# Group 0 of a transformer block rebuilt: fp32 q, k, v, rotation in PSUM, mean square from x^T, group 1 rotated between its steps

**Profiler page.** How to read it: one execution, slowest core, us unless ns; L and a number is a source line. 1 busy time by engine, 2 the same in 40 slices (tenths; PEclk the granted TensorE clock), 3 DMA queues, 4 the chain that set the end, 5 groups by cost and what they waited for, 6 DMA issues and landing times.

```text
span 121.7 us, 2393 instructions
## 1 busy us (share of the span) xinstructions
PE 104.9 (86%) x768; PEld 100.5 (83%) x768; DVE 86.7 (71%) x207; ACT 53.0 (44%) x140; POOL 53.5 (44%) x59
## 2 busy tenths in 40 slices
PE   0658487983977999979999999999999999999991
PEld 0548366863867999969999999999999999999990
DVE  0587985789999976986889598688947453756411
ACT  4083578651951493143137624224562422455300
POOL 0065787756399429734033543402344231244610
PEclk9999869999687699999999999999999999999999
DMA  3999995000000000000000200000020000020011
GB/s 93 241 296 416 424 422 229 7 3 0 5 0 0 0 3 0 5 0 0 0 5 0 86 3 0 5 0 0 0 86 5 0 3 0 16 78 0 3 37 54
DMA packets 3421, 7.69 MB, mean 63 GB/s; under 512 B 592, under 2 KB 1616, under 8 KB 3408
## 3 DMA queue, kind: packets, MB, share of 16 engines
q1 hardware_dynamic: 3120, 7.25, 16.3%
q10 hardware_dynamic: 288, 0.27, 1.1%
HBM read 6.47 MB, written 1.05 MB: 62 GB/s over the span
## 4 chain that ended last, share of the span: by engine, by line
PE 63%; DVE 19%; issue 6%; DMA 4%; ACT 3%; POOL 1%; SPq 1%; DVEq 0%; POOLq 0%
PE ps_gu L367 34%; DVE kbd L562 4%; DMA wqkv<-in_w_qkv 4%; PE ps_s L305 4%; PE ps_a L264 3%; PE ps_a L262 3%; PE ps_a L263 3%; PE ps_d L262 3%; PE ps_d L263 3%; PE ps_d L264 3%; PE ps_a L330 2%; DVE rot_b L526 2%; DVE qkT L556 1%; PE ps_t L340 1%; PE ps_s L340 1%
## 5 line engine op out<-in xcount | busy, mean ns | idle before, releaser
L953 POOL TENSOR_TENSOR hf_l<-hf,hf_h 128x256 fp32r<-128x256 f32 x32 | 24.3, 758 | 45.5 <-ACT hf_h L853 45.5
L367 PE MATMUL ps_gu<-h_h,wgu_h 128*128 128x256 f32 x128 | 28.1, 302 | 0.2 <-ACT h_h L825 0.2
L367 PE MATMUL ps_gu<-h_h,wgu_l 128*128 128x256 f32 x128 | 26.6, 291 | 0.0
L367 PE MATMUL ps_gu<-h_l,wgu_h 128*128 128x256 f32 x128 | 26.6, 290 | 0.0
L846 ACT ACTIVATE th<-ps_gu 128x256 f32<-128x256 f32 x32 | 12.2, 382 | 24.9 <-PE ps_gu L367 24.8
L853 ACT ACTIVATE hf_h<-hf 128x256 fp32r<-128x256 f32 x32 | 13.2, 412 | 20.0 <-DVE hf L657 20.0
L367 PEld LDWEIGHTS ps_gu<-h_h,wgu_h 128*128 128x128 f32 x128 | 21.0, 200 | 0.6 <-ACT h_h L825 0.4
L648 DVE SCALAR_TENSOR_TENSOR sg<-th,ps_gu 128x256 f32<-128x256 f32 x32 | 13.3, 417 | 11.2 <-ACT th L846 10.8
L367 PEld LDWEIGHTS ps_gu<-h_l,wgu_h 128*128 128x128 f32 x128 | 20.8, 199 | 0.0
L367 PEld LDWEIGHTS ps_gu<-h_h,wgu_l 128*128 128x128 f32 x128 | 20.7, 199 | 0.0
L657 DVE TENSOR_TENSOR hf<-sg,ps_gu 128x256 f32<-128x256 f32 x32 | 13.4, 418 | 0.8
(11 more groups left out here) (117 smaller groups left out, 208.4 us busy)
## 6 DMA issues: line engine op xcount, KB each, us to landing
wgu<-in_w_gu SPq DMA_DIRECT2D x4, 512.0 KB, 10.4
wd<-in_w_d SPq DMA_DIRECT2D x2, 512.0 KB, 12.6
xk<-in_x_tok SPq DMA_DIRECT2D x1, 768.0 KB, 10.1
out_x<-xk SPq DMA_DIRECT2D x3, 256.0 KB, 2.2
pb<-in_pack_b SPq DMA_DIRECT2D x1, 576.0 KB, 8.5
xt<-in_xT SPq DMA_DIRECT2D x1, 512.0 KB, 9.2
wqkv<-in_w_qkv SPq DMA_DIRECT2D x1, 320.0 KB, 5.0
pa<-in_pack_a SPq DMA_DIRECT2D x1, 288.0 KB, 3.1
```

What stands on the lines that cost most here:

```text
L367: mm = pe.matmul(ps_gu[:, n % RING, part, :], w[:, m, span(part * KH + k, 1, P)], h[:, k, :], start=(step == 0 and k == 0), stop=(step == ...
L953: pool.tensor_tensor(hf_l[:, m], hf[:, m], hf_h[:, m].bitcast(F32), ALU.subtract).then_inc(hf_lo, 1)
```

**Timings so far.**

- time, median of 3 runs: 124.03 us (123.91 to 125.08)
- profiled execution: span 121.7 us
- TensorE busy: 104.9 us (86%)
- VectorE busy: 86.7 us (71%)
- ScalarE busy: 53.0 us (44%)
- GpSimd busy: 53.5 us (44%)

**Computes.**

```python
def ada_rms(x, t, w, tw):
    n = x * rsqrt(mean(square(x), axis=-1, keepdims=True) + EPS)
    return n * (w * (1.0 + t @ tw.T))[:, None, :]

h = ada_rms(x, time_emb, ln1_w, ln1_tw)
q, k, v = h @ Wq.T, h @ Wk.T, h @ Wv.T          # 8 heads, 1, 1, of 32
q, k = apply_rope(q, pos_ids), apply_rope(k, pos_ids)
attn = softmax(q @ k^T / sqrt(32))               # inside each sequence of 32
x = x + (attn @ v) @ Wo.T
h = ada_rms(x, time_emb, ln2_w, ln2_tw)
return x + silu(h @ Wg.T) * (h @ Wu.T) @ Wd.T
```

**Modification.**

- Q, k and v of all groups come from plain fp32 matmuls (2 for a tile instead of 6); the high and low parts of x and of the q/k/v weights are gone, with the ScalarE, VectorE and GpSimd work that made them.
- Group 0's mean square comes from x^T: ScalarE squares it, and TensorE sums it against a column of ones. For the other groups the scale and eps move into ScalarE's instructions.
- Groups 0 and 1 are rotated out of PSUM, by instructions that take rstd as a scalar, with no scaled tables, and group 1's are put between the steps of group 0. For groups 2 and 3 GpSimd makes the tables.
- The keys are transposed first, into PSUM, ahead of the queries. The scaling of x for the second norm moves to ScalarE, and h2 is modulated in place in PSUM.
- Three matmuls on zeros run before the first product; the transfers of x are reordered and merged; `low_down(1)` moves from GpSimd to VectorE; ScalarE's weight splits stand later in its program.

```diff
@@ sync
-            sp.dma_start(xk[:, 0:CT, :], x_tok[:, 0:CT]).then_inc(in_xk[0], 16)
-            sp.dma_start(xt[:, 1], xT[:, 1]).then_inc(in_xt[1], 16)
+            sp.dma_start(xt[:, 1:GROUPS], xT[:, 1:GROUPS]).then_inc(in_xt[1], 16)
             sp.dma_start(pb[:, :], pack_b).then_inc(in_pb, 16)
-            sp.dma_start(xt[:, 2:GROUPS], xT[:, 2:GROUPS]).then_inc(in_xt[2], 16)
+            sp.dma_start(xk[:, 0:2 * CT, :], x_tok[:, 0:2 * CT]).then_inc(in_xk[0], 16)
@@ tensor
+            def busy(n):
+                for _ in range(n):
+                    pe.matmul(ps_d[:, 0:HIDDEN], zero[:, 0:P], zero[:, :], start=True, stop=True)
+            def sum_squares(c):
+                for k in range(KH):
+                    mm = pe.matmul(ss_ps(c), sqT[:, k, span(c, 1, P)], one[:, :], start=(k == 0), stop=(k == KH - 1))
+                mm.then_inc(ssT_ready, 1)
             def qkv(g, c):
-                for step, (x, w) in enumerate(((hx_h, wqkv_h), (hx_l, wqkv_h), (hx_h, wqkv_l))):
...
-                        mm = pe.matmul(bank_qkv(g, c), x[:, g, k, span(c, 1, P)], w[:, k, :],
-                                       start=(step == 0 and k == 0), stop=(step == 2 and k == KH - 1))
+                for k in range(KH):
+                    mm = pe.matmul(bank_qkv(g, c), hx[:, g, k, span(c, 1, P)], wqkv[:, k, :],
+                                   start=(k == 0), stop=(k == KH - 1))
@@ vector
+            def turn_b(g, c):
+                t = g * CT + c
+                dve.wait_ge(rstd1_ready, t + 1)
+                dve.wait_ge(sin_ready, 3)
+                dve.wait_ge(qkv_ready, t + 1)
...
+                    ins = dve.scalar_tensor_tensor(out=b[:, :, to], in0=q[:, :, frm], scalar=rstd1[:, t:t + 1],
+                                                   in1=sin[:, half, t, :].unsqueeze(1).broadcast_to([P, HEADS + 1, HALF]),
+                                                   op0=ALU.mult, op1=ALU.mult)
+            def turn_a(g, c):
...
+                dve.scalar_tensor_tensor(out=q, in0=q, scalar=rstd1[:, t:t + 1],
+                                         in1=cos[:, t, :].unsqueeze(1).broadcast_to([P, 2 * (HEADS + 1), HALF]),
+                                         op0=ALU.mult, op1=ALU.mult).then_inc(rot_ready, 1)
+            def join(g, c):
+                dve.tensor_tensor(qk_rot[:, c, :], bank_qkv(g, c)[:, 0:QK], rot_b[:, c, :], ALU.add).then_inc(qk_ready, 1)
+            def turn_tile(g, c):
...
+                dve.transpose(bank_kT(g, c), qk_rot[:, c, HEADS * HD:QK]).then_inc(qkT_ready, 1)
+                dve.transpose(qkT[:, c, 0:HEADS * HD], qk_rot[:, c, 0:HEADS * HD])
+            def spread_k_tile(g, c):
+                dve.wait_ge(qkT_ready, done(g, c, 1))
+                dve.tensor_tensor(kbd[:, c, :, :], bank_kT(g, c).unsqueeze(1).broadcast_to([P, BPT, SEQ]),
+                                  mask.unsqueeze(2).broadcast_to([P, BPT, SEQ]), ALU.mult).then_inc(kbd_ready, 1)
             def modulate_x2(g, c, n):
-                t = bank_t(g, c, n).rearrange("p (k n) -> p k n", k=KH)
-                dve.tensor_tensor(by_batch(h2, c, n), by_batch(t, c, n), per_batch(mod[1], g, c, n),
-                                  ALU.mult).then_inc(h2_ready, n)
+                x = by_batch(bank_x(g, c, n))
+                dve.tensor_tensor(x, x, per_batch(mod[1], g, c, n), ALU.mult).then_inc(h2_ready, n)
@@ vector, the order after tile 1's context
-            add_attention(0, 0, 1)
-            tables(1)
-            mean_square_2(0, 0, 1)
-            rotate_b(1, 0, 1)
-            add_attention(0, 1, 1)
-            scale_x(0, 0, 1)
-            rotate_b(1, 1, 1)
-            mean_square_2(0, 1, 1)
-            modulate_x2(0, 0, 1)
-            scale_x(0, 1, 1)
+            add_attention(0, 0)
+            turn_a(1, 0)
+            add_attention(0, 1)
+            join(1, 0)
+            turn_b(1, 1)
+            turn_a(1, 1)
             modulate_x2(0, 0, 1)
+            join(1, 1)
+            modulate_x2(0, 1, 1)
             low_x2(0, 0, 1)
-            modulate_x2(0, 1, 1)
             low_x2(0, 1, 1)
...
+            turn_tile(1, 0)
+            spread_k_tile(1, 0)
+            turn_tile(1, 1)
+            spread_k_tile(1, 1)
@@ scalar
+            def square_xT(c):
+                act.activation(sqT[:, :, sl], xt[:, 0, :, sl], ACT.Square,
+                               scale=float(HIDDEN) ** -0.5).then_inc(sqT_ready, 1)
+            def mean_xT(c):
+                act.activation(ms1[:, c:c + 1], ss_ps(c), ACT.Identity, bias=eps[:, :]).then_inc(ms1_ready, 1)
+            def scale_x(g, c):
+                act.activation(xn[:, c, :], xk[:, t, :], ACT.Copy, scale=rstd2[:, t:t + 1]).then_inc(xn_ready, 1)
...
             high_x2(0, 1, 1)
+            high_gu(1)
             copy_qkv(3, 1)
+            tanh(0, 0)
             high_gu(2)
+            tanh(0, 1)
             high_gu(3)
             high_down(0)
+            high_hidden(0, 0)
+            high_down(1)
@@ gpsimd
+            def tables(g):
+                pool.wait_ge(rstd1_ready, CT * (g + 1))
...
-            low_x(1)
-            low_x(2)
             modulate_x(3)
+            power_1(CT, CT)
             low_gu(0)
-            low_x(3)
-            power_1(1)
-            power_2(0, 0, 1)
-            power_2(0, 1, 1)
+            power_2(0, 1)
+            power_2(1, 1)
             low_gu(1)
```

More of the change, by code:

```diff
@@ L217, in span, with ring, own @@
             return slice(c * width, (c + n) * width)
+        def ring(n):
+            return ps_gu[:, n].rearrange("p u t -> p (u t)")
+        def own(c):
+            return (ps_s[:, :], ring(RING - 1))[c]
         def bank_s(g, c, n):
-            return ps_gu[:, 0].rearrange("p u t -> p (u t)") if (g, c) == (0, 1) else ps_s[:, :]
+            if g == 0:
+                return own(c)[:, 0:HG * P]
+            return ps_s[:, span(c, n, HG * P)]
         def bank_t(g, c, n):
-            return ps_gu[:, 1].rearrange("p u t -> p (u t)") if (g, c) == (0, 1) else ps_t[:, :]
+            if g == 0:
+                return own(c)[:, HG * P:2 * HG * P]
+            return ps_t[:, span(c, n, HG * P)]
@@ L226, in bank_p @@
         def bank_p(g, c):
-            if g:
-                return (ps_s, ps_t)[c][:, 0:HIDDEN]
-            return bank_s(g, c, 1)[:, span(c, 1, HIDDEN)]
-        def bank_qkv(g, c):
[L234 to L240, removed]
+            if g == 0:
+                return own(c)[:, 0:HIDDEN]
@@ new lines, in bank_p, with bank_x, bank_kT @@
+            return (ps_s, ps_t)[c][:, 0:HIDDEN]
+        def bank_x(g, c, n):
+            if g == 0:
+                return own(c)[:, HIDDEN:2 * HIDDEN].rearrange("p (k n) -> p k n", k=KH)
+            return ps_t[:, :].rearrange("p (k n) -> p k n", k=KH)[:, :, span(c, n, P)]
+        def bank_qkv(g, c):
+            return ((ps_a[:, 0, :], ps_a[:, 1, :]), (ps_d[:, :], ps_t[:, :]),
+                    (ring(0), ring(1)), (ps_a[:, 0, :], ps_a[:, 1, :]))[g][c][:, 0:QKV]
+        def bank_kT(g, c):
+            return ((ps_a[:, 0, :], ps_a[:, 1, :]), (ps_d[:, :], ps_t[:, :]))[g][c][:, QKV:QKV + HD]
@@ L242, in per_batch, with ss_ps, by_batch @@
+        sums = (ps_d[:, 0:HIDDEN], ps_a[:, 1, 0:HIDDEN])
+        def ss_ps(c):
+            return own(c)[:, 0:1]
         def per_batch(m, g, c, n):
             return m[:, :, bass.ds(g * GB + c * BPT, n * BPT)].unsqueeze(3).broadcast_to([P, KH, n * BPT, SEQ])
-        def by_batch(ap, c, n):
-            return ap[:, :, span(c, n, P)].rearrange("p k (b s) -> p k b s", s=SEQ)
+        def by_batch(ap):
+            return ap.rearrange("p k (b s) -> p k b s", s=SEQ)
         def modulate_tiles(engine, g, c, n):
-            return engine.tensor_tensor(by_batch(hx[:, g], c, n), by_batch(xt[:, g], c, n), per_batch(mod[0], g, c, n),
+            sl = span(c, n, P)
+            return engine.tensor_tensor(by_batch(hx[:, g, :, sl]), by_batch(xt[:, g, :, sl]), per_batch(mod[0], g, c, n),
@@ L276, in norm_scale @@
                 mm.then_inc(mod_ps, 1)
-            def qkv(g, c):
[L281 to L284, removed]
-                for step, (x, w) in enumerate(((hx_h, wqkv_h), (hx_l, wqkv_h), (hx_h, wqkv_l))):
[L286 to L292, removed]
-                        mm = pe.matmul(bank_qkv(g, c), x[:, g, k, span(c, 1, P)], w[:, k, :],
-                                       start=(step == 0 and k == 0), stop=(step == 2 and k == KH - 1))
+            def sum_squares(c):
+                pe.wait_ge(sqT_ready, c + 1)
+                pe.wait_ge(const_ready, 1)
+                for k in range(KH):
+                    mm = pe.matmul(ss_ps(c), sqT[:, k, span(c, 1, P)], one[:, :], start=(k == 0), stop=(k == KH - 1))
+                mm.then_inc(ssT_ready, 1)
+            def qkv(g, c):
+                if g == 0:
+                    pe.wait_ge(hx_ready[0], c + 1)
+                    pe.wait_ge(in_wqkv, 16)
+                else:
+                    pe.wait_ge(hx_ready[1], CT * g)
```

(138 more changed lines are left out.)

353 lines of the change are left out of this document (155 added, 198 removed).

**Outcome.** Run time went down by 4.9%.

The changed kernel takes 117.93 us (median of 5, 117.39 to 120.36) where the kernel before takes 125.01 us (5 runs, 123.91 to 125.49); the ratio is 0.951, with a 95% interval of 0.942 to 0.960. The profiled execution is one of 120.36 us, span 118.5 us, in which TensorE's clock was low from 8 to 19 us; three of the other four executions have spans of 115.4, 115.5 and 116.0 us at a mean granted clock of 1.0.

What follows compares the result with a forecast made beforehand. Until group 1's scores at 37.4 us a chain through all engines, VectorE busiest, was taken as the bound; afterwards TensorE. Span 121.7 - 6.9 + 0.5 = 115.3 us, time 117.4 us as span stands 2.3 us under the median; range 114.8 to 120.6.

Steps and rivals of the forecast that it cites:

- the start of the scores: Group 1's scores, after the MLP's first matmul near 27.3 us, were to start near 30.5 instead of 37.4 us.
- the tables and the splits that go: Ahead of q, k, v and the rotations: removing the scaled tables and two splits was counted as 1.5 us.
- the 2.3 us up to the time: The profiled span stands 2.3 us under the median time, so 115.3 us of span was given as 117.4 us.
- three instructions run long: VectorE beside GpSimd: scaling of x 2.42 us, spread of k 2.47 us, its second tile about 2 us.
- 2.1 us goes ahead of the MLP: Long VectorE instructions would read PSUM or move to ScalarE, saving 2.1 us before the MLP's first matmul.
- The spreads' part: Before group 1's scores: keys ready about 2.2 us after the MLP's first matmul, closing the 1.8 us gap.
- the change leaves TensorE's work behind the scores as it is: From group 1's scores to the end, TensorE is full with 84.3 us of its own work, left unchanged.
- 0.5 us of new stalls: Cost put on fp32 q, k, v, later weight splits and low_down(1) loading VectorE: 0.5 us in all.
- chunks starved by the later weight splits: MLP chunks 2 to 7: four stalls give back 7 us, time 124.5 us; slower by over 1% had 0.02.
- the clock: At the MLP's start the clock of 0.54 followed an idle TensorE; only part was taken back, no separate size.
- fp32 q, k, v: In the q, k, v products, plain fp32 was to cost TensorE about as much as six split matmuls.

**Why the prediction was right, and which of its steps were off.**

The forecast was 117.4 us with a range of 114.8 to 120.6, and faster with a chance of 0.93. The time is 117.93 us, and the ratio is 0.951 (0.942 to 0.960).

**The main cause.** Between group 0's first attention add and group 1's scores VectorE no longer stands still while GpSimd makes the low parts of the weights. 5.6 of the 7.4 us by which the scores come earlier are this stand-still and the low clock of TensorE that came with it. From that add to the scores:

| kernel | add to first MLP matmul | add to group 1's scores |
|---|---|---|
| before | 7.45 us | 13.87 us |
| before, keys through PSUM and scaling on ScalarE | 7.25 | 11.64 |
| before, fp32 q, k, v | 7.55 | 11.79 |
| before, both of these | 7.33 | 10.25 |
| before, GpSimd's five large low parts cut to 8 columns | 5.39 | 8.31 |
| changed | 5.27 | 8.25 |
| changed, the same low parts cut | 5.27 | 8.24 |

With the cut, which touches nothing on VectorE, the old kernel crosses this stretch as fast as the changed one (8.31 and 8.25 us), and the changed kernel gains nothing there from the same cut. So 5.6 us of the old stretch were due to GpSimd's low parts, and the new order of group 1's rotation is worth no more than 0.1 us there by itself. In time the cut takes the old kernel to 118.45 us (ratio 0.967) and the changed one to 115.57 us (0.942, its own is 0.951), so 2.9 us stay between them. They must lie ahead of the add, since from the add to the scores the two are even and behind the scores the changed one is slower (84.2 and 82.85 us); no run takes that part of the change to pieces.

How the change ended the stand-still is shown for its second half alone. From the first MLP matmul to the scores it was 6.42 us. With only the keys spread from PSUM and the scaling on ScalarE it is 4.39 us, all of it TensorE's work at a granted clock of 0.63, and with fp32 q, k, v besides 2.92 us at 1.00, as with the cut, although the first spread starts 0.17 us behind GpSimd there. In the first half, from the add to the MLP, the same two kernels gained no more than 0.2 us (7.25 and 7.33), and only the changed kernel gets the 2 us of the cut (5.27 us). Two of its edits can have done it, and no run parts them. Group 1 is rotated in PSUM there, and passes beside GpSimd's first low part (0.51 us for a rotation). And ScalarE makes the weights' high parts later, so that GpSimd's second low part starts behind the first MLP matmul (31.14 and 30.17 us), where before it started ahead of it:

```profile
26.94 2.34 POOL L966 TENSOR_TENSOR wgu_l<-wgu,wgu_h 128x1024 fp32r<-128x1024 f32 x1
```

The Trainium skill, page "SBUF — State Buffer", section "SBUF: two separate sides", tells of a pair of ports that VectorE and GpSimd share as an exclusive lock, held for a whole instruction, which VectorE also takes when it has two inputs in SBUF and GpSimd reads SBUF, or when it works in a 2-port mode. By that rule the trace agrees: the instructions that stood have SBUF operands alone and ended 0.15 to 0.3 us behind GpSimd's (they took 2.42, 2.47, 2.22 us), and those with one input in PSUM, and the transposes of VectorE, took their usual 0.25 to 0.5 us beside the same GpSimd instructions.

**Right: the start of the scores.** The forecast put the MLP's first matmul at 27.3 and group 1's scores at 30.5 us. In the changed kernel with only a later instruction moved (the low part of the second half of Wd back on GpSimd), profiled at the full clock, they come at 27.05 and 30.00 us, after 30.97 and 37.39 before. Of the 7.4 us, 5.6 us lie in the stretch above and 1.7 us ahead of it, where 1.5 us had been forecast for the tables and the splits that go. The full sum is partly luck: the scores come 0.5 us earlier than forecast and the rest takes 0.5 us more (30.00 + 85.35 = 115.35 us of span, forecast 115.3). And 115.3 us of span with the 2.3 us up to the time is 117.6 us, not 117.4; in the changed kernel a time is 1.9 to 2.1 us above its span.

**Right in the sum, too narrow in the reason: "three instructions run long".** The forecast listed the three and took their excess as the gain. With those instructions moved and nothing else, the kernel took 122.43 us, 0.993 of the time before, with an interval that holds 1. The step that failed is the scaling's "2.1 us goes ahead of the MLP": its stand-still passed to the next SBUF-only instruction, a rotation that took 2.22 in place of 0.45 us, and from the add to the MLP it was 7.25 us (7.45 before). It is GpSimd's 2.4 us that have to be waited out by whichever such instruction comes first. The spreads' part held, 4.39 in place of 6.42 us. That this gain is hardly seen in the time of that kernel has other reasons too, for its profiled execution lost 1.9 us ahead of the add, where nothing had been edited. The forecast's sum held because the changed kernel has no VectorE instruction but transposes left in the whole stretch that works on SBUF alone.

**Mis-sized: "the change leaves TensorE's work behind the scores as it is", with 0.5 us of new stalls.** From the scores to the end it is 84.3 us before and 85.35 us in the changed kernel, 1.0 us more, although the old kernel lost 1.5 us there to a low clock that the new one doesn't have: from group 1's scores to group 2's, TensorE is busy 23.3 us before, at a granted clock of 0.93, and 21.8 us at 1.00 in the old kernel with only the keys through PSUM and the scaling on ScalarE. So new costs of 2.5 us stand against old ones of 1.5. Between those two scores TensorE stands idle for 2.0 us in place of 0.9 (a wait for GpSimd in the old kernel): a gap of 1.3 us where it waits for VectorE's low part of Wd, 0.4 us for the copy of the turned probabilities and 0.3 us for the scaled x, both on ScalarE; and it is busy 0.5 us longer. About 0.9 us more lies in the groups without attention trouble: from group 2's scores to the end the changed kernel and its two variants need 60.9 to 61.0 us, the old kernel and three of its variants 60.05 to 60.13 us, and in the fourth (60.84 us) it is the last output that takes 0.8 us longer to end. The cause of the 0.9 us is open (below).

**Did not come: chunks starved by the later weight splits.** The forecast's way to the other side was four such stalls of the MLP and 124.5 us. TensorE never waits for a low part of Wg or Wu in the changed kernel; the one stall of the kind is the 1.3 us for Wd's.

**Half right: the clock.** The forecast took part of the low clock back, since it followed an idle TensorE. The stretch at the MLP's start went from a granted clock of 0.54 to 1.00. But the changed kernel still has executions with a low clock, earlier: in the profiled one TensorE stood idle from 5.45 to 6.95 and again for 1.03 us before 8.59 us, with the positions landing 1.5 us later than in the profile at the full clock (VectorE's first instruction at 6.15 against 4.62 us), and then ran at 0.56 and 0.52 (1.2 of 2.4 GHz for most of it) from 8 to 19 us although it was busy 10.41 of 11.00 us. That execution starts the scores 3.15 us later than the one at the full clock. This makes up the spread of 117.4 to 120.4 us, half as wide as the forecast's own range (114.8 to 120.6); the sum had no term for it.

**Wrong as a cost: fp32 q, k, v.** That they cost TensorE about as much as six split matmuls was a little too much, and harmless: at the full clock a tile's two take 0.70 us from the first's start to the last's end, where the six took 1.13. By themselves, in the kernel before, they gave 0.980 (0.961 to 0.9996). But 2.1 of the 2.6 us at the scores came in the stretch after the add, where the first spread of k took 0.28 in place of 2.47 us, because it started 0.1 us ahead of GpSimd's instruction and not 0.1 us behind it.

**What to carry to other kernels.**

Where a VectorE instruction of half a microsecond shows 2 us or more, look at what GpSimd does at that moment before its own size is blamed. Moving the slow instruction away doesn't help if the next one also has all its operands in SBUF: what is left to try is an input in PSUM for every VectorE instruction in GpSimd's window (2.0 us here, for the spreads of k), or another place for the GpSimd work. To learn what such overlap costs in all, cut GpSimd's instructions to a few columns and leave the rest: here one such run took the old kernel to 0.967 of its time (4.0 us), and the whole change to 0.951. Then cut them in the changed kernel too: the 2.9 us that stay between the two belong to something else.

**What the runs showed of the hardware.**

- The stand-still is for the whole of GpSimd's instruction and is decided by who comes first: a spread of k that began 0.1 us ahead of a 2.4 us GpSimd instruction took 0.28 us, one that began 0.1 us behind it took 2.47 us and ended 0.15 us after it (34.87 and 34.72 us). With GpSimd's large low parts cut, even a scaling of 128x8 took 1.24 us in place of 0.15, beside GpSimd's split of x^T.
- A VectorE transpose from SBUF to SBUF isn't held up (0.47 us beside GpSimd), nor is an instruction with one input in PSUM and the other in SBUF: in the changed kernel a rotation of 128x288 takes 0.51 us inside GpSimd's 24.05 to 26.41 us.

```profile
25.21 0.51 DVE L541 SCALAR_TENSOR_TENSOR ps_d<-ps_d,rstd,cos 128x288 f32<-128x288 f32 x1
```

- Not expected, and its cause not shown: the same fp32r matmuls of the MLP, 128x256, at a granted clock of 1.00, start 0.239 us apart in pairs in all kernels made from the changed one and 0.235 us in all made from the one before. The trace of the changed kernel, and that of the kernel before with both parts:

```profile
98.45 0.40 PE L395 MATMUL ps_gu<-h_h,wgu_h 128*128 128x256 f32 x2
98.69 0.40 PE L395 MATMUL ps_gu<-h_h,wgu_l 128*128 128x256 f32 x2
98.93 0.40 PE L395 MATMUL ps_gu<-h_l,wgu_h 128*128 128x256 f32 x2
```

```profile
97.62 0.40 PE L363 MATMUL ps_gu<-h_l,wgu_h 128*128 128x256 f32 x2
97.85 0.40 PE L363 MATMUL ps_gu<-h_h,wgu_h 128*128 128x256 f32 x2
98.09 0.40 PE L363 MATMUL ps_gu<-h_h,wgu_l 128*128 128x256 f32 x2
```

The tensors lie elsewhere in SBUF and PSUM in the two; whether that is the reason wasn't tried.
